# Query and key projections: every second PSUM copy on VectorE instead of ScalarE

**Profiler page.** One profiled execution on the slowest core, in us unless ns is written; L12 is line 12 of the kernel. 1 busy time (PEld: TensorE's weight loads), 2 busy tenths in 40 slices (PEclk: granted clock), 3 DMA queues, 4 the chain that ended last, 5 costly groups with the idle time before them and its releaser, 6 DMA issues.

```text
span 2442.2 us, 29121 instructions; the slowest of 8 cores (2428.7 to 2442.2 us)
## 1 busy us (share of the span) xinstructions
PE 1832.9 (75%) x9522; PEld 883.7 (36%) x9522; DVE 934.3 (38%) x1308; ACT 667.4 (27%) x954; POOL 351.9 (14%) x375
## 2 busy tenths in 40 slices
PE   2588888862698999858878979766598158888886
PEld 1333333322344444324334434332343133333332
DVE  2366776513112100046434425100022236777661
ACT  2332222213333333311232140410321233322221
POOL 1123322211000000001010000010000112232221
PEclk9999999985799999979999999999699569999998
DMA  7422220127432211165535534232785641111011
GB/s 179 64 69 70 69 70 35 54 82 172 89 104 104 87 70 70 69 190 181 176 120 155 180 119 140 70 104 87 210 307 195 185 68 70 69 70 70 35 44 60
DMA packets 110609, 266.23 MB, mean 109 GB/s; under 512 B 4848, under 2 KB 50048, under 8 KB 110464
## 3 DMA queue, kind: packets, MB, share of 16 engines
q0 software_dynamic: 43264, 142.62, 20.0%
q1 hardware_dynamic: 67200, 121.75, 15.5%
HBM read 201.43 MB, written 83.89 MB: 117 GB/s over the span
## 4 chain that ended last, share of the span: by engine, by line
PE 69%; DMA 13%; ACT 8%; issue 5%; DVE 4%; POOL 1%; ACTq 0%; POOLq 0%; DVEq 0%; SPq 0%; PEldq 0%
PE mm L309 19%; PE big L807 10%; PE mm L679 8%; PE big L326 7%; PE big L376 7%; PE big L876 3%; PE big L573 3%; DMA wl<-f_wr 3%; ACT pTs L795 3%; PE mm L395 2%; PE mm L341 2%; DMA Kb<-S_K 2%; PE pt L222 2%; ACT xnf L282 2%; DVE ctxsb L816 1%
## 5 line engine op out<-in xcount | busy, mean ns | idle before, releaser
L807 PE MATMUL big<-Vb,pTs 128*128 128x512 bf16 x1056 | 252.9, 394 | 113.2 <-ACT pTs L795 59.8
L222 PE MATMUL pt<-idb_sb,wl 128*128 128x128 bf16 x640 | 80.9, 306 | 257.6 <-DMA wl<-f_wr 73.2
L679 PE MATMUL mm<-Kb,qblk 128*128 128x512 bf16 (+3 forms) x1152 | 237.5, 367 | 35.1 <-DMA Kb<-S_K 27.9
L376 PE MATMUL big<-wvT,relu 128*128 128x512 bf16 x768 | 170.9, 379 | 35.9 <-POOL relu L365 35.9
L807 PEld LDWEIGHTS big<-Vb,pTs 128*128 128x128 bf16 x1056 | 101.2, 100 | 253.0 <-issue 152.7
L365 POOL TENSOR_TENSOR relu<-relu 128x512 bf16<-128x512 bf16 x128 | 160.8, 1258 | 86.2 <-ACT relu L362 85.2
L679 PEld LDWEIGHTS mm<-Kb,qblk 128*128 128x128 bf16 x1152 | 111.1, 99 | 160.9 <-issue 47.5
L222 PEld LDWEIGHTS pt<-idb_sb,wl 128*128 128x128 bf16 x640 | 61.9, 137 | 277.1 <-issue 277.1
L816 DVE TENSOR_SCALAR ctxsb<-big,liv 128x512 bf16<-128x512 f32 x64 | 48.1, 751 | 296.1 <-PE big L807 290.9
L309 PE MATMUL mm<-xn2f,wqT 128*128 128x512 bf16 x512 | 128.7, 419 | 12.2 <-ACT xn2f L282 12.2
L692 DVE TENSOR_SCALAR srow<-mm 128x512 f32<-128x512 f32 (+3 forms) x114 | 74.8, 656 | 137.4 <-PE mm L679 137.1
(11 more groups left out here) (125 smaller groups left out, 2385.8 us busy)
## 6 DMA issues: line engine op xcount, KB each, us to landing
Kb<-S_K SPq DMA_DIRECT2D x36, 1024.0 KB, 8.5
Vb<-S_V POOLq DMA_DIRECT2D x72, 512.0 KB, 5.0
x<-x SPq DMA_DIRECT2D x8, 2048.0 KB, 12.6
S_x<-x POOLq DMA_DIRECT2D x8, 2048.0 KB, 8.1
x1t<-S_x SPq DMA_DIRECT2D x8, 2048.0 KB, 10.8
x1c<-S_x SPq DMA_DIRECT2D x8, 2048.0 KB, 10.0
S_x<-x1c POOLq DMA_DIRECT2D x8, 2048.0 KB, 8.8
x2c<-S_x SPq DMA_DIRECT2D x8, 2048.0 KB, 10.7
```

The lines of the kernel that those rows point to most:

```text
L222: last = e.transpose(pt[ptk][:, 128 * ic:128 * ic + 128], wli[:, 128 * ic:128 * ic + 128], idb[:])
L376: last = e.matmul(big[sl][:, 512 * h:512 * h + 512], relu_b[:, S * ic + 128 * m:S * ic + 128 * m + 128], wvT[:, 1024 * ic + 512 * h:1024 * ...
L679: last = e.matmul(mm[k][:, 0:N], qh[:, 512 * ic + 128 * s:512 * ic + 128 * s + 128], Kb[kbi % 3][:, 512 * ic:512 * ic + N], start=(ic == 0 ...
L807: last = e.matmul(acc_ap(s), pTs4[s][kbi][:, 128 * j:128 * j + 128], vb3[:, j, :], start=(kbi == 0 and j == 0), stop=(kbi == b and j == jmax))
```

**Starting point.**

| what | value |
|---|---|
| median of 2 runs | 2447.09 us (2443.52 to 2450.66) |
| the profiled execution | 2443.77 us, span 2442.2 us |
| PE busy, whole span | 1832.9 us (75%) |
| VectorE busy, whole span | 934.3 us (38%) |
| ScalarE busy, whole span | 667.4 us (27%) |
| one tile of the stage, 848 to 892 us | PE busy 40.48 us, DVE 3.15 us, ACT 16.29 us, granted clock 0.97 |

**Computes.**

```python
def _L0_attn_ref(in_features, w_q, w_k, w_v, w_o):
    q = jnp.einsum('oi,bsi->bso', w_q, in_features)
    k = jnp.einsum('oi,bsi->bso', w_k, in_features)
    v = jnp.einsum('oi,bsi->bso', w_v, in_features)
    s = in_features.shape[-2]
    scores = jnp.einsum('bqd,bkd->bqk', q, k) / jnp.sqrt(jnp.asarray(k.shape[-1], q.dtype))
    causal = jnp.tril(jnp.ones((s, s), dtype=bool))
    scores = jnp.where(causal[None, :, :], scores, -jnp.inf)
    att = jax.nn.softmax(scores, axis=-1)
    ctx = jnp.einsum('bqk,bkd->bqd', att, v)
    return jnp.einsum('oi,bsi->bso', w_o, ctx)

x = x + 0.5 * _L0_ffn_ref(_layernorm(x, axis=-1), ...)
x = x + _L0_attn_ref(_layernorm(x, axis=-1), ...)
x = x + 0.5 * _L0_ffn_ref(_layernorm(x, axis=-1), ...)
```

**Modification.** In `p1b_B` the copies of the projections with even `oc` stay on ScalarE, and those with odd `oc` become a `tensor_copy` on VectorE. Names read and written, and all else, stay the same.

```diff
                 proj_node(S1, xf, (xfk,), wT, wkey, oc, k)
-                g.node("scalar", lambda e, k=k, oc=oc, dst=dst: e.copy(
-                    dst[:, S1 * oc:S1 * oc + S1], mm[k][:, 0:S1]),
-                    reads=(f"MM{k}",), writes=(dkey,))
+                eng = "scalar" if oc % 2 == 0 else "vector"
+                if eng == "scalar":
+                    g.node("scalar", lambda e, k=k, oc=oc, dst=dst: e.copy(
+                        dst[:, S1 * oc:S1 * oc + S1], mm[k][:, 0:S1]),
+                        reads=(f"MM{k}",), writes=(dkey,))
+                else:
+                    g.node("vector", lambda e, k=k, oc=oc, dst=dst: e.tensor_copy(
+                        dst[:, S1 * oc:S1 * oc + S1], mm[k][:, 0:S1]),
+                        reads=(f"MM{k}",), writes=(dkey,))
         if mid is not None:
             mid()
```

**After the run.** Run time stayed within half a per cent, down by 0.25%.

| | before | after |
|---|---|---|
| median (31 and 32 runs) | 2445.44 us | 2439.35 us |
| ratio, 95% interval | 1 | 0.9975 (0.9969 to 0.9982) |
| profiled execution, its time and span | 2443.77 us, span 2442.2 us | 2438.96 us, span 2437.4 us |

The ratio makes 2445.4 x 0.0025 = 6.1 us, with an interval of 4.4 to 7.6 us. The medians are over all executions, while the ratio leaves out the disturbed ones, in which the cores of one die, or of both, show a lower granted clock; each kernel had some.

A forecast was written before the change was run, and what follows sets the result against it. The prediction took TensorE to set the time in the second stage's query and key projections. ScalarE's 37.5 us lay off the path and both VectorE deadlines held, so the terms summed to 0 us: 2446 us, range 2437 to 2457 us.

The forecast's parts named there:

- TensorE never waits for these copies, so ScalarE's 37.5 us are worth nothing.: Second-stage query and key projections: TensorE waits only for transposed input, 12.2 us; the 37.5 us ScalarE sheds is off the path.
- A copy on VectorE takes about 0.66 us, far under the 1.73 us of a projection.: Query and key projections: VectorE evicts a PSUM tile in about 0.66 us, while one projection takes 1.73 us.
- The statistics and the normalization now stand behind the last key copy, but both deadlines hold, by 2 and 4 us.: After each key projection: value copy near 8.3 us against 10.4 us; normalization near 9.7 us against transposes at 13.8 us.
- The sum is 0 us on the path.: Whole kernel: moving 64 of 128 copies to VectorE adds or saves 0 us on the path that sets the end.
- 2446 us, range 2437 to 2457 us, no change.: Whole kernel's forecast time: 2446 us, range 2437 to 2457 us, chance 0.95 of staying within 2%.
- The strongest way named to the other side: VectorE's chain overruns 5 us a tile, TensorE idles 35 us over 7 tiles, giving 2482 us; slower by over 2%: 0.03.

**Why the prediction was right on the copies and missed the load.**

The main cause of the measured 6.1 us: the 2 MB load of the activations of tile 4 no longer runs at the same time as the loads of the value weights, for which TensorE waits ahead of the projections. With that load alone held back and all copies left on ScalarE, the kernel took 2437.93 us against 2444.73 us, a ratio of 0.9974 (0.9964 to 0.9984); the change gave 0.9975.

- **"TensorE never waits for these copies, so ScalarE's 37.5 us are worth nothing."** Right. TensorE's only wait at the query and key projections, for the transposed input, was 12.2 us before and is 11.9 us after, the stage from the first query matmul to the start of the last value copy took 389.6 and 389.3 us, and the changed kernel with the load let out early again took 2445.79 us against 2444.73 us, ratio 1.0001.
- **"A copy on VectorE takes about 0.66 us, far under the 1.73 us of a projection."** Right; it took 0.69 us. The 0.66 us was the mean of a row with four shapes and an f32 output, so that it came this near is partly luck.
- **"The statistics and the normalization now stand behind the last key copy, but both deadlines hold, by 2 and 4 us."** Right. The normalization ended 9.4 us after the value matmuls began (forecast 9.7), the transposes came at 13.8 us. The first value copy ended near 868.56 + 2.17 / 2 - 861.51 = 8.1 us (forecast 8.3), and its bank was wanted at 871.87 - 861.51 = 10.4 us.
- **"The sum is 0 us on the path."** This is the step that failed. Order was looked at as a possible cost, against the deadlines of TensorE alone, and transfers got no term. The normalization of tile 1 has a second follower: it frees the input buffer (x1t) into which the 2 MB load of tile 4 goes, and so lets that load start. Behind VectorE's new copies the start moved from 619 to 674 us. In the kernel before TensorE transposes the value weights from 616 to 642 us; they come in pieces of 256 KB through two buffers; on the slowest cores the pieces landed in 7.0 us beside the big load and in 3.6 us without it. TensorE's waits for them, mean of the eight cores, fell by 19.7 - 13.7 = 6.0 us, all ahead of the first projection. In the profiled executions the first projection began 4.9 us earlier. What follows the last value copy took 1404.5 us before and 1406.9 us after, a difference smaller than that between the cores of one kernel (1399 to 1409 us before).
- **2446 us, range 2437 to 2457 us, no change.** The time, 2439.35 us, is in the range and within 2%, but the point is 6.65 us too high, and "no change" was wrong by an amount that is small and clear of the noise. That the time still lies in the range is owed to the 20 us of its width, not to a term of the sum. The strongest way named to the other side, slower by 35 us through TensorE idling, did not occur: the transposes came 13.8 us after the value matmuls began, as before.

That only tile 0 matters is shown from both sides. With one copy of 128 on VectorE, the last key copy of tile 0, the time was 2439.64 us, ratio 0.9981 (0.9972 to 0.9991); with 56 copies, all but those of tile 0, it was 2448.39 us, ratio 1.0013. From tile 1 on a later load has no weights to collide with: the last piece of them was transposed near 642 us in the kernel before.

**What to carry to other kernels.**

When work moves to an engine that was idle, look at what that engine was running ahead with: here one early instruction of it freed a buffer, and the freed buffer started a transfer. Where a prefetch that nobody needs yet overlaps loads that TensorE is waiting for, try to hold it, with a dependency of its own, until those have landed. Here one dependency on one load did all that 64 moved copies did (2437.93 and 2439.35 us), and it does not hang on which engine happens to be busy.

**What the runs showed of the hardware.**

Two DMA streams from different queues shared the 16 DMA engines, though TensorE waited for only one of them. In the kernel before, between 618 and 634 us, the 2 MB load had 45.2% of the engines' time and moved 2.10 MB; the weight queue had 34.2% and moved 0.85 MB. In the kernel after, where the weight queue was alone, it had 63.3% and moved 1.55 MB. From 620 to 630 us the engines were busy 96% of the time before and 67% after (cores 6 and 5).

The Trainium skill, "DMA: Bandwidth & Descriptors", section "Queues, rings and completion order", states that each DMA engine takes packets in turn from the queues for which it has work. These shares are in line with it; in which order the packets ran was not read from the trace.

That a load of 14.5 us costs TensorE 6 us may surprise, since each weight load is small. But a piece is issued only when the transposes have freed one of the two buffers, so a piece that lands late also holds back the issue of the next load into its buffer: before, one issue of an a_wv piece was 7.7 us behind the one ahead of it, as these issues of GpSimd show (timeline, idle before it):

```profile
624.44 0.53 POOL L85 DMA_DIRECT2D wl<-a_wv  x1 [3.88 <-PE pt L222]
632.13 0.53 POOL L85 DMA_DIRECT2D wl<-a_wv  x1 [7.16 <-PE pt L222]
```

In the kernel after the issues of a_wv are 2.2 to 3.0 us apart.
